# Third layer of a four-layer transformer kernel: value transfers ordered behind the keys, identity products added on TensorE

### What is the reference?

```python
# N, T, D, H = sequences, 1024, 288, 16; DH = 18
def _attention(x, qkv_w, qkv_b, proj_w, proj_b):
    n, t, d = x.shape
    scale = DH ** (-0.5)
    qkv = x @ qkv_w + qkv_b
    qkv = qkv.reshape(n, t, 3, H, DH)
    q, k, v = (qkv[:, :, 0], qkv[:, :, 1], qkv[:, :, 2])
    attn = jnp.einsum('nthd,ntkd->nthk', q * scale, k)
    attn = jax.nn.softmax(attn, axis=-1)
    out = jnp.einsum('nthk,ntkd->nthd', attn, v)
    out = out.transpose(0, 2, 1, 3).reshape(n, t, d)
    return out @ proj_w + proj_b

# the block around it
x = x + gate_msa * _attention(_modulate(_layernorm(x), shift_msa, scale_msa), qkv_w, qkv_b, proj_w, proj_b)
x = x + gate_mlp * _mlp(_modulate(_layernorm(x), shift_mlp, scale_mlp), fc1_w, fc1_b, fc2_w, fc2_b)
```

### Which lines change?

In the third layer only. SyncE and GpSimd each wait, before they issue the transfers of a chunk's values, until all key transfers of both queues have landed. TensorE issues 40 identity products into bank 6 between the last product of qkv and its wait for masks, queries and keys; and in each of the eight rounds of maxima, after the wait that frees the round's banks, eight identity products into the first of these banks, ahead of the round's own products.

```diff
@@ sync: cross_loads()
                     for what, h0, n, r0 in C_BLOCKS[e]:
                         tile = (c_q, c_k, c_v)[what]
+                        if what == 2:
+                            sp.wait_ge(c_loaded[1], C_PIECES[1])
+                            sp.wait_ge(c_loaded_pool[1], C_PIECES[1])
                         for g in range(GROUP // 2):
                             sp.dma_start(tile[TILE_HEADS * g:TILE_HEADS * g + HD, h0:h0 + n],
                                          stage[e][r0:r0 + HD * n, g * QUARTER:(g + 1) * QUARTER]).then_inc(c_loaded[what], 16)
@@ gpsimd
                         for what, h0, n, r0 in C_BLOCKS[e]:
                             tile = (c_q, c_k, c_v)[what]
+                            if what == 2:
+                                pool.wait_ge(c_loaded[1], C_PIECES[1])
+                                pool.wait_ge(c_loaded_pool[1], C_PIECES[1])
                             for g in range(GROUP // 2, GROUP):
                                 pool.dma_start(...).then_inc(c_loaded_pool[what], 16)
@@ tensor: cross_attention()
                     for e in range(4, C_CHUNKS):
                         for n in range(2):
                             part(e, n)
+                    keep_awake(6, 40)
                     pe.wait_ge(c_masks_loaded, 32 * GROUP)
                     pe.wait_ge(c_loaded[0], C_PIECES[0])
                     pe.wait_ge(c_loaded_pool[0], C_PIECES[0])
@@
                             pe.wait_ge(c_half1_staged, C_CHUNKS)
                         else:
                             pe.wait_ge(c_max_done, r - 1)
+                        keep_awake(4 * (r % 2), 8)
                         for x in range(4):
                             for g in range(GROUP):
                                 b = 4 * r + x
```

### Where does the old version spend its time?

How to read it: one execution, slowest core, us unless ns; L and a number is a source line. 1 busy time by engine, 2 the same in 40 slices (tenths; PEclk the granted TensorE clock), 3 DMA queues, 4 the chain that set the end, 5 groups by cost and what they waited for, 6 DMA issues and landing times.

```text
span 1045.8 us, 14792 instructions; the slowest of 8 cores (1034.1 to 1045.8 us)
## 1 busy us (share of the span) xinstructions
PE 898.3 (86%) x5883; PEld 559.3 (53%) x5883; DVE 654.6 (63%) x1075; ACT 492.1 (47%) x894; POOL 207.4 (20%) x210
## 2 busy tenths in 40 slices
PE   1846999999887997899999988999689889948977
PEld 1633333333256885533333327888578778836436
DVE  4524799999157484699999708466253664726923
ACT  1311468777734232347877773461125153212753
POOL 2025800000002030580000000001388000305800
PEclk9976999999998998899999999999758999977988
DMA  6256200000050014630000005300622410143200
GB/s 168 62 152 158 72 1 2 3 1 1 2 147 35 1 34 112 163 100 3 2 1 2 1 1 160 42 1 22 138 66 59 119 35 2 50 105 93 59 2 12
DMA packets 21968, 57.14 MB, mean 55 GB/s; under 512 B 4854, under 2 KB 10116, under 8 KB 21899
## 3 DMA queue, kind: packets, MB, share of 16 engines
q1 hardware_dynamic: 16747, 40.76, 15.8%
q0 software_dynamic: 5152, 15.44, 5.5%
HBM read 32.96 MB, written 0.34 MB: 32 GB/s over the span
## 4 chain that ended last, share of the span: by engine, by line
PE 67%; DVE 14%; DMA 8%; SPq 6%; ACT 3%; issue 2%; DVEq 0%; ACTq 0%
PE ps L1333 15%; PE ps L1576 13%; PE ps L1561 11%; PE ps L1531 8%; DVE maxima L1177 4%; SPq L604 4%; PE ps L1669 3%; PE ps L1671 3%; PE ps L1670 3%; DMA k_stack<-low 2%; PE ps L1319 2%; ACT prob L930 2%; DMA q_stack<-neg_parts 2%; PE ps L1447 2%; DMA c_k<-stage 1%
## 5 line engine op out<-in xcount | busy, mean ns | idle before, releaser
L1177 DVE TENSOR_REDUCE maxima<-ps 128x2 f32<-128x1024 f32 x288 | 341.1, 1221 | 95.3 <-PE ps L1531 91.7
L930 ACT ACTIVATE prob<-ps 128x512 f32<-128x512 f32 x576 | 303.1, 601 | 148.9 <-PE ps L1561 146.3
L1576 PE MATMUL ps<-prob,V 128*32 128x512 f32 (+1 forms) x1280 | 175.6, 565 | 0.8 <-ACT prob L930 0.5
L1561 PE MATMUL ps<-q_stack,k_stack 56*128 56x512 f32 x512 | 151.0, 475 | 18.7 <-ACT prob L930 10.4
L1561 PEld LDWEIGHTS ps<-q_stack,k_stack 56*128 56x128 f32 x512 | 66.2, 185 | 149.5 <-ACT prob L930 111.4
L1531 PE MATMUL ps<-k_stack,q_stack 54*128 54x512 f32 x608 | 119.5, 451 | 22.5 <-DMA k_stack<-low 17.5
L1531 PEld LDWEIGHTS ps<-k_stack,q_stack 54*128 54x128 f32 x608 | 57.8, 191 | 65.8 <-DVE maxima L1177 30.5
L949 ACT ACTIVATE hid<-ps 128x512 f32<-128x512 f32 (+1 forms) x63 | 35.7, 567 | 88.9 <-PE ps L1333 77.2
L1669 PE MATMUL ps<-w_hi,hid_hi 128*128 128x288 f32 x234 | 71.3, 305 | 0.0
L1670 PE MATMUL ps<-w_hi,hid_lo 128*128 128x288 f32 x234 | 69.0, 295 | 0.0
L1671 PE MATMUL ps<-w_lo,hid_hi 128*128 128x288 f32 x234 | 69.0, 295 | 0.0
(11 more groups left out here) (168 smaller groups left out, 1481.9 us busy)
## 6 DMA issues: line engine op xcount, KB each, us to landing
ada_tile<-ada_w SPq DMA_DIRECT2D x3, 1944.0 KB
raw<-w_fc POOLq DMA_DIRECT2D x12, 432.0 KB, 4.2
raw<-w_fc POOLq DMA_DIRECT2D x12, 384.0 KB, 5.4
raw<-w_qkv SPq DMA_DIRECT2D x8, 432.0 KB, 11.0
q_stack<-high SPq DMA_DIRECT2D x24, 144.0 KB
k_stack<-high SPq DMA_DIRECT2D x24, 144.0 KB
mods<-mods_scratch SPq DMA_DIRECT2D x3, 864.0 KB, 4.3
raw<-w_fc_x POOLq DMA_DIRECT2D x8, 220.5 KB, 4.0
```

What stands on the lines that cost most here:

```text
L930: nc.scalar.activation(prob[:, turn % 2, k], ps[:, u % 3], ACT.Exp, scale=ATTN_SCALE).then_inc(exp_done, 1)
L1177: nc.vector.reduce_max(dst, ps[:, bank:bank + 2], AX_X).then_inc(aux_free, 1)
L1561: ins = nc.tensor.matmul(ps[:, u % 3, j * width:(j + 1) * width], k_of(head, SROWS, slice(kc * P, (kc + 1) * P)), q_of(l, head, SROWS, col ...
L1576: ins = nc.tensor.matmul(ps[TILE_HEADS * j:TILE_HEADS * (j + 1), 7, 0:width], V[:, kc, head * VW:head * VW + TILE_HEADS], prob[:, turn % 2 ...
```

### What were the times without the change?

| what | value |
| --- | --- |
| measured, three executions | 1056.65, 1061.3, 1045.87 us (median 1056.65) |
| the profiled execution | 1047.59 us, span of its slowest core (core 2) 1045.8 us |
| busy share of the span | TensorE 86%, VectorE 63%, ScalarE 47%, GpSimd 20% |
| TensorE's mean granted clock, that core | 0.930 of full |
| third layer: end of qkv on TensorE; first product of the maxima | about 741 us, 750.44 us |
| third layer: first and last start of SyncE's key transfers; of its value transfers | 732.6 and 736.9 us; 737.7 and 742.9 us |
| third layer, first product of the score loop | 776.25 us |
| 32 weighted-value records at the granted clock 0.50; at 1.00 | 1.86 us; 1.01 us |
| four head transposes at 0.50; at 1.00 | 1.04 us; 0.59 us |

### Did it help?

Change in run time: +2.0%.

The changed kernel took 1086.14 us, median of four executions (1068.47 to 1142.79), beside 1058.97 us before. The ratio to the kernel before is 1.0196, 95% interval 1.0114 to 1.0279; it and the median do not match because in two of the four executions some cores had a lower mean clock than the rest (0.900 on one core at 1093.66 us, 0.804 to 0.845 on four cores at 1142.79 us), and the ratio leaves these two out. So the change makes the kernel slower, by about 20 us; the interval leaves room for 12 to 29, and rests on two executions of the changed kernel. The profiled execution took 1068.47 us, with 1066.7 us as the span of its slowest core (core 5).

The account below looks back on a forecast made before the run. Bounds: TensorE waiting for the last keys, then VectorE in eight rounds of maxima. Maxima 12.7 us later, less about 1.7 us from the clock, net 11 us slower: 1064 us from a base of 1053, 8 in 10 between 1055 and 1076.

Parts of the forecast that it names:

- The step on the rounds: Eight rounds of maxima: 16 more records make a round about 3.85 us, TensorE sets the pace, maxima end 12.7 us later.
- GpSimd's later weight loads: GpSimd's weight loads in the third layer: start some 4 us later and have room.
- The step on the start: Ahead of the rounds: keys land some 5 us earlier, but 40 products keep TensorE until about 750.3; rounds start as late.
- The refund from the clock: First score steps: clock stays at 1.00, so weighted values and transposes run faster, returning about 1.7 us.
- the hold's waits: Waits ahead of the value transfers: counted only as keys landing some 5 us earlier, with no cost for the waits.

### Why the time came out almost twice as far above as forecast

**What made the kernel slower.** Eight identity products in each of the eight rounds of maxima. Before, TensorE's packed products of a round took 2.16 us at half clock, VectorE's reduction of a round 2.30 us, and the two worked on alternate banks; TensorE had 0.14 us to spare per round. The eight products take 1.98 us and the packed ones, now at full clock, 2.03, so a round became 4.02 us and the eight rounds, to the last reduction, 32.6 us instead of 20.3, on every core. This is 12.3 us of a loss of some 20 (ratio 1.0196, interval 1.0114 to 1.0279). With the products and no hold on the values it was 32.6 us as well, with four products instead of eight 26.4, and with none, but hold and the 40 products in place, 20.3. The cause of these 12.3 us is shown.

**The step on the rounds was right.** The prediction took 16 records at 0.11 us, a round of 3.85 us, TensorE as the pacemaker, and the last maximum 12.7 us later. The chain of waits after has 4.02 us per round and no reduction in it until the last. The 16 records were priced a little low (1.98 us, not 1.8); from the end of qkv to the last maximum 13.0 us were added, median of the cores. It also said that GpSimd's later weight loads have room: the rest of the layer, from the turned-back heads on, took 87.2 us against 87.5.

**The step on the start was right.** It said that the hold lets the keys land some 5 us earlier and that the 40 products eat this. With the hold alone the first round came 4.4 us sooner behind qkv (5.5 against 9.9 us). With the 40 products added it came at 8.9 us, the time the products take: 80 records in 8.93 us, 0.112 us each. The Trainium skill, "TensorE: Matmul & The Clock Gate", section "Wait — 56ns, not 53.3ns?", gives 55.6 ns from start to start of warm products of 128 columns; a record of these float32 products took twice that, which agrees if a record stands for two such steps, and no run here shows that it does. The first eight products of the rounds then made it 10.6 us.

**The refund from the clock was mis-sized.** The prediction had 1.7 us come back in the first score steps because the clock would stay at 1.00. The clock was full in the rounds, but TensorE then waits for the last reduction and the transfer of the negated maxima, 7.9 us in which it is busy for 4.0 with 32 transposes. The clock fell to 0.50 at 788 us, just ahead of the score loop, and the granted clock between 790 and 800 us was 0.60. From the loop's first product to its last transpose the median went from 41.8 to 41.4 us: a refund of 0.4.

**The step that failed: the hold's waits were put at nothing.** The prediction counted the hold only as earlier keys and gave its waits in SyncE's stream no cost. They cost about 5 us some 250 us later, in the fourth layer. The fourth layer's attention went from 68.3 to 72.1 us and the rest behind it from 38.6 to 39.9, with not a line of that code changed. On all eight cores SyncE issued the second of the four small transfers that bring the negated maxima for the attention's last pass 0.37 us late, so TensorE stood 1.2 instead of 0.83 us ahead of the last pass, and on seven cores its clock went to half some 13 us earlier than before. What costs is the clock: four cores in either kernel had the same 14 us at half clock early in this attention; before, it took them 66.9 to 67.4 us, and after, with 13.5 to 13.7 us more at half clock near its end, 72.0 to 72.4. The one core after whose clock only dipped (3.4 us) took 69.9 us, where the same core before took 69.7. Three runs tie this to SyncE's stream and not to the extra TensorE work: the kernel before, with only as many waits on values long reached added on SyncE, had the same 0.37 us, 70.4 us of attention and took 1.0058 (1.0019 to 1.0098) of the time before; the products without the hold had 0.83 us and 68.1; and the whole change with one wait more had 0.86 us, 68.4 us on the six cores that can be compared, and 1.0119 (1.0056 to 1.0182) of the time before, where the change had 1.0196. So the place of the issues in the stream decides, by a single instruction. The traces have 8 KB transfers of instructions at that point: on core 2 after at 997.60 and 999.21 us, both within the four issues; before at 995.06, within them, and at 998.53, behind them. So it is everywhere: on all 40 cores of the five kernels with the 0.37 us two such transfers start within the four issues, on all 24 cores of the three without it one does. That fits a fetch that SyncE had to wait for, but which engine a fetch serves is not in the trace, so this last link is argued and not shown.

**The sum.** In the third layer, with 0.7 us for the later start, 0.7 + 12.3 - 0.4 = 12.6 us against 11 forecast; in the fourth layer 3.8 + 1.3 = 5.1 against nothing. Together 17.7, or 1.017, inside the measured interval. The range, 1055 to 1076 us, did not hold the median of 1086.14; 1.0196 times the base of 1053 us that the prediction used is 1073.6, inside it and near its upper end. The range was built on one cause, and on a base that itself scattered by 15 us.

**Left open.** Of the 1.3 us behind the attention only a part can be the early fall of the clock, since the products alone, with an attention as long as before, also showed 39.7 us there. Where the gap of 1.2 us stood, the clock did not fall early on every core (30 of the 40 cores of five kernels), and what decides on a core is not shown. And 1.0196 is loosely known; the interval of the kernel with one wait more overlaps its own. By the median of the eight cores' spans the two are apart: 1057.8 and 1058.7 us in the two executions of the change that its ratio uses, 1052.4 to 1054.8 us in the four with one wait more. The hold alone came out 3.0 us faster by this measure (1037.6 against 1040.6), though its stages add up to 0.7 only, so its cost in the fourth layer may be smaller in most executions than in the profiled one.

### To carry to other kernels

Before filling an engine's idle time with products that only keep its clock up, check that it has idle time: in the loop of the two engines here the slack was 0.14 us per round, the filler 1.98, and the packed products took 2.03 us at full clock and 2.16 at half, so there was hardly anything to win. Ordering the transfers that are waited for ahead of those that are not was the good part: alone it brought the first round 4.4 us closer to qkv and made the kernel 4.8 us faster (ratio 0.9954, interval 0.993 to 0.9978). And when unchanged code far behind an edit gets slower on all cores, compare the issue times of its short transfers in the two traces, and try the edit once more with an instruction without effect beside it.

### What did the runs show of the hardware?

- Products on small row groups (26 rows, four groups side by side) hardly follow TensorE's clock: a round of 32 records took 2.16 us at a granted clock of 0.50 and 2.03 at 1.00, while 16 records of 128-row products took 3.42 and 1.98 us.
- Nor did they hold it up: with the 40 products ahead of them and no others between, the rounds began at a clock of 1.00 and were at 0.50 from 5 us on (core 3), although TensorE was busy 4.31 of these 5.00 us.
- A few waits on values long reached, added to SyncE's stream, cost 0.58% (6.1 of 1051 us; 3.4 us by the median of the cores' spans) and came with a delay of 0.37 us in an issue some 250 us later. In the changed kernel one wait more took this delay away.
- A gap of 1.2 us instead of 0.83 us on TensorE ahead of the last pass was followed by half a clock for 20 us or more on most cores: 30 of 40 in the five kernels that had it, 3 of 22 in the three that had not. The Trainium skill, "TensorE: Matmul & The Clock Gate", section "What's actually happening", says that the gate is set by how busy the array has been recently. The traces agree, and show how small a difference can tip it: the gap was 0.82 to 0.84 us on the cores with the products alone, of which two of eight fell early, and 1.18 to 1.22 us with the hold alone, of which seven of eight did.
